# Second-layer rows of a gated graph network summed in place, relu fused, held block moved

**Profile.** The page is one execution under the profiler, slowest core; times in us unless marked ns, Lnnn a source line. Parts: engine busy times, 40 slices in busy tenths (PEclk is TensorE's granted clock), DMA queues, the critical chain, the costliest instruction groups (busy, mean ns, idle before and its releaser), DMA issues.

```text
span 1049.6 us, 10108 instructions
## 1 busy us (share of the span) xinstructions
PE 963.1 (92%) x4420; PEld 316.4 (30%) x4420; DVE 163.5 (16%) x244; ACT 115.8 (11%) x187; POOL 52.2 (5%) x67
## 2 busy tenths in 40 slices
PE   5777989999999999999999999999999999987932
PEld 1112323333333333333333333333333333322310
DVE  0000100200111110101111110102201012254553
ACT  1001100200100110011000110001200001232320
POOL 2000000000000000000000000000000000023333
PEclk9999999999999999999999999999999999998955
DMA  9999999999999999999799999999879999998000
GB/s 365 417 416 421 420 421 421 421 421 421 420 421 419 421 420 380 421 421 420 305 406 423 420 401 349 399 411 421 352 299 404 416 421 421 422 421 342 13 18 30
DMA packets 56908, 393.08 MB, mean 374 GB/s; under 512 B 6400, under 2 KB 8736, under 8 KB 9760
## 3 DMA queue, kind: packets, MB, share of 16 engines
q1 hardware_dynamic: 55440, 388.26, 90.0%
q0 software_dynamic: 1424, 4.17, 1.1%
HBM read 390.31 MB, written 2.10 MB: 374 GB/s over the span
## 4 chain that ended last, share of the span: by engine, by line
PE 75%; DMA 17%; DVE 3%; POOL 2%; issue 1%; SPq 1%; ACT 1%; POOLq 0%; DVEq 0%; ACTq 0%
PE shared_acc L556 36%; PE open_acc L547 17%; DMA ring<-adj_t 12%; PE nh_acc L547 4%; PE ni_acc L547 4%; PE r_acc L547 3%; PE z_acc L547 3%; PE shared_acc L547 2%; DMA held<-adj_t 2%; DMA out<-summed 2%; PE z_acc L634 2%; PE ni_acc L628 1%; POOL stats L518 1%; PE r_acc L625 1%; POOL summed L522 1%
## 5 line engine op out<-in xcount | busy, mean ns | idle before, releaser
L556 PE MATMUL shared_acc<-ring,xr 128*64 128x512 f32 x896 | 390.2, 592 | 2.0 <-DMA ring<-adj_t 2.0
L556 PE MATMUL shared_acc<-ring,hr 128*64 128x512 f32 x896 | 390.3, 593 | 0.0
L547 PE MATMUL open_acc<-ring,xr 128*64 128x512 f32 x896 | 208.9, 609 | 31.3 <-DMA ring<-adj_t 29.2
L556 PEld LDWEIGHTS shared_acc<-ring,xr 128*64 128x64 f32 x896 | 122.1, 137 | 253.8 <-issue 253.2
L556 PEld LDWEIGHTS shared_acc<-ring,hr 128*64 128x64 f32 x896 | 122.1, 137 | 0.0
L547 PEld LDWEIGHTS open_acc<-ring,xr 128*64 128x64 f32 x896 | 63.8, 139 | 169.9 <-issue 125.7
L547 PE MATMUL open_acc<-held,xr 128*64 128x512 f32 x256 | 58.0, 596 | 4.9 <-DMA held<-adj_t 4.9
L547 PE MATMUL open_acc<-ring,hr 128*64 128x512 f32 x224 | 50.4, 594 | 0.0
L547 PE MATMUL z_acc<-ring,hr 128*64 128x512 f32 x176 | 45.2, 592 | 0.0
L547 PE MATMUL r_acc<-ring,hr 128*64 128x512 f32 x176 | 45.2, 592 | 0.0
L399 DVE TENSOR_TENSOR gate_in<-open_acc,gate_in 64x512 f32<-64x512 f32 x16 | 10.2, 678 | 212.2 <-ACT gate_in L305 212.2
(11 more groups left out here) (84 smaller groups left out, 525.7 us busy)
## 6 DMA issues: line engine op xcount, KB each, us to landing
ring<-adj_t SPq DMA_DIRECT2D x336, 1024.0 KB, 16.2
held<-adj_t SPq DMA_DIRECT2D x32, 1024.0 KB, 17.7
xr<-x_rows SPq DMA_DIRECT2D x8, 256.0 KB, 20.9
x_keep<-x_pack POOLq DMA_DIRECT2D x8, 256.0 KB, 6.5
out<-summed POOLq DMA_DIRECT2D x7, 256.0 KB, 2.6
out<-summed SPq DMA_DIRECT2D x1, 256.0 KB, 2.2
squared<-wih_t POOLq DMA_DIRECT2D x2, 48.0 KB, 7.2
w_gate<-whh_t POOLq DMA_DIRECT2D x2, 48.0 KB, 7.0
```

The costliest lines, as they stand in the source:

```text
L547: done = pe.matmul(acc[h][own(t), :], rows_of[:, b.chunk, TQ * k + t, :], tile_of(b, k, t, h), start=first, stop=last)
L556: done = pe.matmul(shared_acc[h][own(z), :], rows_of[:, b.chunk, TQ * k + t, :], tile_of(b, k, t, h), start=first, stop=last)
```

**Timings so far.**

| | before |
|---|---|
| median of 3 executions | 1052.54 us (1050.76 to 1052.6) |
| profiled execution, its span | 1051.45 us, 1049.6 us |
| TensorE busy | 963.1 us (92%) |
| VectorE, ScalarE, GpSimd busy | 163.5, 115.8, 52.2 us |
| read from HBM | 390.31 MB |
| the chain that ended last | PE 75%, DMA 17%, DVE 3%, POOL 2% |

**Task.**

```python
def _ggc(x, adj, W, wih, whh, bih, bhh):
    m = adj @ (x @ W)
    gi = m @ wih.T + bih
    gh = x @ whh.T + bhh
    i_r, i_z, i_n = jnp.split(gi, 3, axis=-1)
    h_r, h_z, h_n = jnp.split(gh, 3, axis=-1)
    r = jax.nn.sigmoid(i_r + h_r)
    z = jax.nn.sigmoid(i_z + h_z)
    n = jnp.tanh(i_n + r * h_n)
    return (1.0 - z) * n + z * x
h = jax.nn.relu(_ggc(x, adj, W1, wih1, whh1, bih1, bhh1))
return jax.nn.relu(_ggc(h, adj, W2, wih2, whh2, bih2, bhh2))
...
x = _layernorm(x + _L0_gnn_ref(...), axis=-1)
```

**Modification.**

- The sum of a layer-2 row with x goes into that row's slice of `part`, its squares into that row's slice of `xr`, and its statistics into a slice of `stats` of their own. The wait of the sum on the previous row's store is gone, and so are the buffers `summed` and `squared`.
- The relu of layer 2 is no longer a ScalarE step: the mix writes `fresh`, the turn reads it, and the sum with x takes the larger of the turned value and zero on the way. The turn puts the chunks in row order, so that the sum reads its bank contiguously.
- In the last phase the held block, which closes row 7, comes fifth instead of eleventh; rows 5, 0, 2, 4 and 6 change their pairs of accumulators accordingly.

```diff
@@ -26,7 +26,7 @@
 
 
 PHASES = ["OOOOOOOD", "OOHOOOODS", "OOHOSOODS", "OSHOSEOEODS", "OSHSOESEODS", "OSHSESEOSEEDS", "OSHSESESESEDS",
-          "ESHSESESESEDSES", "EEEEEEEEEEH"]
+          "ESHSESESESEDSES", "EEEEHEEEEEE"]
 
 EARLY = [[], [], [],
          [(0, 1, "rz"), (0, 2, "rz")],
@@ -34,9 +34,9 @@
          [(0, 3, "rz"), (0, 4, "rz"), (2, 3, "n"), (2, 4, "n")],
          [(1, 4, "rz"), (1, 5, "rz"), (3, 4, "n"), (3, 5, "n")],
          [(0, 5, "open"), (2, 5, "rz"), (2, 6, "rz"), (4, 5, "n"), (4, 6, "n"), (0, 6, "rz")],
-         [(1, 6, "open"), (3, 6, "shared"), (1, 7, "open"), (3, 7, "shared"), (5, 6, "open"), (5, 7, "open"),
-          (0, 7, "shared"), (2, 7, "open"), (4, 7, "shared"), (6, 7, "open")]]
-LAST_H = "shared"
+         [(1, 6, "open"), (3, 6, "shared"), (1, 7, "open"), (3, 7, "shared"), (5, 6, "shared"), (5, 7, "shared"),
+          (0, 7, "open"), (2, 7, "shared"), (4, 7, "open"), (6, 7, "shared")]]
+LAST_H = "open"
 
 
 QUARTER, SHARED_QUARTER, GATES_LENGTH = 1.72, 3.43, 2.6
@@ -168,9 +168,7 @@
         work = sb("work", [P, HALF])
         new = sb("new", [P, HALF])
         fresh = sb("fresh", [P, HALF])
-        summed = sb("summed", [P, KT, D])
-        squared = sb("squared", [P, KT, D])
-        stats = sb("stats", [P, 4, KT])
+        stats = sb("stats", [P, NB, 4, KT])
         minus_half = sb("minus_half", [P, KT])
         w_gate = sb("w_gate", [P, 2, 3 * D])
         bias = sb("bias", [P, 2, 6])
@@ -178,8 +176,8 @@
         ident = sb("ident", [P, P])
 
 
-        w_mid = summed[0:D, 0:2, :]
-        wih = squared[0:D, 0:6, :].rearrange("i (l a) d -> i l (a d)", l=2)
+        w_mid = part[0:D, NB - 1, 0:2 * D].rearrange("i (l d) -> i l d", l=2)
+        wih = part[0:D, NB - 2, 0:6 * D].rearrange("i (l o) -> i l o", l=2)
 
         open_acc = [bank("open_acc0"), bank("open_acc1")]
         shared_acc = [bank("shared_acc0"), bank("shared_acc1")]
...
@@ -243,9 +241,17 @@
         def turned_bank(row):
             return z_acc if row.layer else ni_acc
 
-        def by_half(bank):
-
-            return bank[:, :].rearrange("p (j h d) -> p h j d", h=2, d=D)
+        def summed(row):
+
+            return part[:, row.q, :].rearrange("p (t d) -> p t d", d=D)
+
+        def squared(row):
+
+            return xr[:, row.q, :, :]
+
+        def by_row(bank):
+
+            return bank[:, :].rearrange("p (t d) -> p t d", d=D)
 
         def spread(column):
             return column.rearrange("p (t a) -> p t a", a=1).to_broadcast([P, KT, D])
...
@@ -337,15 +343,11 @@
 
             def relus(row):
                 act.wait_ge(new_ready, row.index + 1)
-                if row.index > NB:
-                    act.wait_ge(h_turned, row.index)
-                target = fresh[:, :] if row.layer else h_keep[:, row.q, :]
-                act.activation(target, work[:, :], ACT.Relu).then_inc(h_ready, 1)
+                act.activation(h_keep[:, row.q, :], work[:, :], ACT.Relu).then_inc(h_ready, 1)
 
             def keep_rows(row):
                 act.wait_ge(h_turned, row.index + 1)
-                act.activation(hr[:, row.q, :, :].rearrange("p (h j) d -> p h j d", h=2), by_half(turned_bank(row)),
-                               ACT.Copy).then_inc(hr_ready, 1)
...
@@ -362,7 +364,7 @@
                     sigmoids(what)
                 if step == TANH:
                     tanhs(what)
-                if step == RELU:
+                if step == RELU and what.layer == 0:
                     relus(what)
                 if step == KEEP:
                     keep_rows(what)
@@ -421,7 +423,7 @@
             def pre_tanh(row):
                 dve.wait_ge(gates_ready, 3 * row.index + 2)
                 dve.wait_ge(r_ready, row.index + 1)
-                if row.index:
+                if 0 < row.index <= NB:
                     dve.wait_ge(h_ready, row.index)
                 then_next(dve.scalar_tensor_tensor(out=work[:, :], in0=nh_acc[:, :], scalar=bias[:, row.layer, 5:6],
                                                    in1=r_gate[:, :], op0=ALU.add, op1=ALU.mult))
@@ -432,32 +434,32 @@
                 then_next(dve.tensor_tensor(work[:, :], v_of(row), new[:, :], ALU.subtract))
                 dve.wait_ge(z_gate_ready, row.index + 1)
                 then_next(dve.tensor_tensor(work[:, :], work[:, :], z_gate[:, :], ALU.mult))
-                dve.tensor_tensor(work[:, :], work[:, :], new[:, :], ALU.add).then_inc(new_ready, 1)
+                if row.index > NB:
+                    dve.wait_ge(h_turned, row.index)
+                dve.tensor_tensor((fresh if row.layer else work)[:, :], work[:, :], new[:, :], ALU.add).then_inc(new_ready, 1)
 
             def norm(row):
                 n = row.index - NB
                 dve.wait_ge(h_turned, row.index + 1)
-                if n:
-                    dve.wait_ge(stored[0], 16 * n)
-                dve.tensor_tensor(summed[:, :, :].rearrange("p (h j) d -> p h j d", h=2), by_half(turned_bank(row)),
-                                  xr[:, row.q, :, :].rearrange("p (h j) d -> p h j d", h=2), ALU.add).then_inc(h_taken, 1)
+                dve.scalar_tensor_tensor(out=summed(row), in0=by_row(turned_bank(row)), scalar=0.0, in1=xr[:, row.q, :, :],
+                                         op0=ALU.max, op1=ALU.add).then_inc(h_taken, 1)
                 dve.wait_ge(h_taken, n + 1)
-                dve.tensor_reduce(stats[:, 0, :], summed[:, :, :], AX.X, ALU.add).then_inc(mean_ready, 1)
+                dve.tensor_reduce(stats[:, n, 0, :], summed(row), AX.X, ALU.add).then_inc(mean_ready, 1)
 
             def scale(row):
                 n = row.index - NB
                 if row is rows[-1]:
                     dve.wait_ge(mean_ready, n + 1)
-                    then_next(dve.tensor_scalar(stats[:, 1, :], stats[:, 0, :], 1.0 / D, None, ALU.mult))
...
                 else:
                     dve.wait_ge(squares_ready, n + 1)
-                then_next(dve.tensor_reduce(stats[:, 2, :], squared[:, :, :], AX.X, ALU.add))
-                dve.tensor_scalar(stats[:, 3, :], stats[:, 2, :], 1.0 / D, EPS, ALU.mult, ALU.add).then_inc(var_ready, 1)
+                then_next(dve.tensor_reduce(stats[:, n, 2, :], squared(row), AX.X, ALU.add))
+                dve.tensor_scalar(stats[:, n, 3, :], stats[:, n, 2, :], 1.0 / D, EPS, ALU.mult, ALU.add).then_inc(var_ready, 1)
                 if row is rows[-1]:
                     dve.wait_ge(root_ready, n + 1)
-                    dve.tensor_tensor(summed[:, :, :], summed[:, :, :], spread(stats[:, 0, :]), ALU.mult).then_inc(norm_ready, 1)
+                    dve.tensor_tensor(summed(row), summed(row), spread(stats[:, n, 0, :]), ALU.mult).then_inc(norm_ready, 1)
 
             for at, n, step, what in steps:
                 if step == FLUSH:
...
@@ -638,13 +640,15 @@
             def turn(row):
                 if row.index == 0:
                     pe.wait_ge(ident_ready, 1)
-                pe.wait_ge(h_ready, row.index + 1)
                 if row.layer:
+                    pe.wait_ge(new_ready, row.index + 1)
                     pe.wait_ge(z_gate_ready, row.index + 1)
+                else:
+                    pe.wait_ge(h_ready, row.index + 1)
                 source = (fresh[:, :] if row.layer else h_keep[:, row.q, :]).rearrange("f (p j) -> f j p", j=JH)
-                bank = turned_bank(row)
+                turned = turned_bank(row)[:, :].rearrange("p (h j d) -> p h j d", h=2, d=D)
                 for j in range(JH):
-                    done = pe.transpose(bank[:, j * P:(j + 1) * P], source[:, j, :], ident[:, :])
+                    done = pe.transpose(turned[:, :, j, :], source[:, j, :], ident[:, :])
                 done.then_inc(h_turned, 1)
 
             def pe_steps(at):
```

More of the change, by code:

```diff
@@ L283, in _ @@
             sp.dma_start(out[last.q].rearrange("h p e -> p h e"),
-                         summed[:, :, :].rearrange("p (h j) d -> p h (j d)", h=2)).then_inc(stored[1], 16)
+                         summed(last).rearrange("p (h j) d -> p h (j d)", h=2)).then_inc(stored[1], 16)
             sp.wait_ge(stored[0], 16 * (NB - 1))
@@ L339, in relus @@
                 act.wait_ge(new_ready, row.index + 1)
-                if row.index > NB:
-                    act.wait_ge(h_turned, row.index)
-                target = fresh[:, :] if row.layer else h_keep[:, row.q, :]
-                act.activation(target, work[:, :], ACT.Relu).then_inc(h_ready, 1)
+                act.activation(h_keep[:, row.q, :], work[:, :], ACT.Relu).then_inc(h_ready, 1)
             def keep_rows(row):
                 act.wait_ge(h_turned, row.index + 1)
-                act.activation(hr[:, row.q, :, :].rearrange("p (h j) d -> p h j d", h=2), by_half(turned_bank(row)),
-                               ACT.Copy).then_inc(hr_ready, 1)
+                act.activation(hr[:, row.q, :, :], by_row(turned_bank(row)), ACT.Copy).then_inc(hr_ready, 1)
             for at, n, step, what in steps:
@@ L450, in scale @@
```

(24 more changed lines are left out.)

**After the run.** Change in run time: -2.6%.

The changed kernel takes 1024.61 us (median of 4 executions, 1024.31 to 1025.41), against 1052.0 us for the kernel before: a ratio of 0.9742, 95% interval 0.9725 to 0.9759. That is 27 us less. The profiled execution took 1024.38 us with a span of 1022.6 us.

What follows compares the result with a forecast made beforehand. After the last load, a chain of rows through the shared buffer `summed` bound the kernel. Stream end near 983, last z gate near 1001 and 15.7 us more gave a span of about 1017; predicted 1019 us, 1011 to 1028.

Steps and rivals of the forecast that it cites:

- The store wait bound the rows: Layer 2: each row's sum with x waits for the previous row's store; VectorE stood 40.0 us over seven rows.
- Half of the gain lies inside the stream: Stream: without z-gate stalls of about 2.1 and 6.5 us and some 3 us more, ends near 983, not 995.
- The relu was on the chain: Each second-layer row's chain: the change drops the 0.63 us ScalarE relu at no visible VectorE cost.
- 3 us of turn waits and slow matmuls: Inside the stream: turn waits and half-clock matmuls, some 3 us that the stream loses.
- The held block's place costs nothing, and brings nothing: Last phase: held block in the middle adds no work, delays ring releases by about 7 us, starves no DMA.
- a drained load queue: Six streamed blocks each land about 7 us later, 42 us in all, giving about 1056 us; chance of slower 0.01.
- A row behind the stream costs about 8 us: Behind the stream: z gate 2.0, sigmoid and tanh 1.3, mix 2.1, turn 1.1, sum 0.7, with gaps about 8 us.
- The last z gate to the end: From the last z gate on: 21.2 us before, less 4.9 store wait and 0.6 relu, 15.7 us remain.

**Why the prediction was right, and which term was too small.**

- **The store wait bound the rows: right, and the main cause.** The prediction said that each row's sum with x waited for the previous row's store, and the next z gate for that sum. This wait is the main cause of the 27 us. With the private slices alone (relu on ScalarE, held block last) the kernel took 1027.15 us against 1051.28 on the same chip: 24 of the 27 us. With only the wait put back into the changed kernel it took 1055.28 us, slower than before the change. VectorE's wait of 40.0 us on stores is absent from the trace after.
- **Half of the gain lies inside the stream: right.** The prediction had the stream of blocks end near 983 us instead of 995. It ends at 982.2; with the private slices alone it ended at 983.8. The z gates' stalls of 2.1 and 6.5 us are gone, and with them the slow matmuls behind the longer one: before, the granted clock from 960 to 980 us was 0.83 of full speed on average, after it is 1.00.
- **The relu was on the chain: right.** The prediction took 0.6 us for each row behind the stream. Fusing it made the kernel 3.0 us faster (1027.15 to 1024.12 with the held block last in both). In the traces of these two runs each row behind the stream is 0.65 us shorter between z gate and turn (5.41 to 4.76 us), and the stream ends 2.0 us earlier, because TensorE waits less for its turns there (0.3 us in all instead of 2.2); the prediction had that second part among its 3 us of turn waits and slow matmuls.
- **The held block's place costs nothing, and brings nothing: right.** The prediction feared a drained load queue only as the way to a slower kernel. With the block last again the changed kernel took 1024.12 us, with it in the middle 1024.61. The last load was issued 11.1 us later with it in the middle (960.7 us against 949.6), more than the 7 us that the prediction gave, but TensorE waited for no load.
- **A row behind the stream costs about 8 us: too small, the one term that was mis-sized.** The prediction had the last z gate start near 1001 us; it started at 1006.46, and nearly the whole miss (1024.6 instead of 1019) is there. From turn to turn a row took 9.3 us. The predicted row was z gate, sigmoid, tanh, mix, turn and sum. The r and n gate matmuls of the next row were left out, because before the change they ran while the store wait lasted (from 1022.7 to 1025.8 us, with the sum only at 1027.6). With that wait gone they stand between the turn and the z gate. The chain of waits after, one row (start, us, what; the lines left out are of 0.03 us or less):

```profile
992.80 1.13 PE z_acc L651 x4
993.92 1.91 PE r_acc L627 x4
995.83 0.73 PE ni_acc L630
...
996.57 0.42 PE ni_acc L630
...
997.00 1.03 PE z_acc L636 x4
...
998.06 0.56 ACT z_gate L338
...
998.64 0.72 ACT new L342
...
999.39 1.23 DVE work L434
...
1000.63 0.70 DVE work L436
...
1001.36 0.70 DVE fresh L439
```

  From the end of the turn (993.92) to the z gate (997.00) it is 3.1 us, in the next row 3.7 us (1002.86 to 1006.52). The prediction had 0.7 us there, the sum: 5.3 us too little over the two rows, against a last z gate that came 5.5 us late. The other terms about cancel: the first turn started 0.8 us late and the mix took 2.7 us instead of 2.1, while the z gate took 1.0 us instead of 2.0 and the second turn 0.75 instead of 1.1. With these matmuls issued ahead of the turn the rows shrank from 9.3 to 8.1 and 7.3 us and the kernel took 1022.16 us, so they were on the chain; part of what that frees goes to the first turn, which then waits for them, and to VectorE's mix, whose first two steps took 1.49 and 1.41 us instead of 0.69 while GpSimd's passes ran.
- **The last z gate to the end: right in size.** 15.7 us were predicted, 16.1 measured (1006.46 to 1022.6), but with some luck. The last z gate took 1.08 us where the 1.98 us of the kernel before had been carried over; that made up for 0.3 us lost in the mix's first step and 0.86 us in a small VectorE step, which both met a GpSimd pass.

What stays open: whether the held block's place or the fused relu makes the store wait cost 4 us more than in the kernel before (the first wait in the stream grew from 4.59 to 10.70 us, the other six did not), and how much of the changed kernel VectorE and GpSimd would give back without their overlap; neither was run.

**What to carry to other kernels.**

A buffer shared by consecutive rows can reach far: one wait on a store held a sum, the sum held a bank, and the bank held TensorE inside a stage that looked bound by matmuls and loads. When a long wait is taken away, list what ran under it, above all the in-order engine's next instructions, and add that to the new chain; it was free only as long as the wait was there. Judge a reordering by the trace of the kernel without the wait: here the move of the held block was worth nothing once the wait was gone, and what it does alone, with the wait in place, was not run.

**What was not expected of the hardware.**

In the changed kernel, whose rows run closer together, VectorE lost time beside GpSimd's passes in both of the last two rows. The mix's first step, 0.69 us alone, took 1.22 us in one and 1.01 us in the other, and a 128x8 step, which takes 0.17 us elsewhere, took 1.03 us. VectorE's and GpSimd's timelines after:

```profile
999.39 1.22 DVE L434 TENSOR_TENSOR work<-h_keep,new 128x512 f32<-128x512 f32 x1 [0.83 <-ACT new L342]
...
1014.04 1.03 DVE L453 TENSOR_SCALAR stats<-stats 128x8 f32<-128x8 f32 x1
```

```profile
999.01 1.04 POOL L515 TENSOR_TENSOR xr<-part 128x512 f32<-128x512 f32 x1
...
1014.00 1.04 POOL L524 TENSOR_TENSOR part<-part,stats 128x512 f32<-128x512 f32 x1
```

The Trainium skill (SBUF — State Buffer, "Who interferes with whom") says that a VectorE instruction with two SBUF inputs contends with a GpSimd instruction that reads SBUF, that the one which comes second is blocked until the first is done, and that reductions are spared. The traces agree: the mix's first step, with two operands in SBUF, did not end until 0.56 us after the pass it had met (1000.61 against 1000.05), and 0.54 us in the last row, so most of its work came after the pass. In a run with the relu back on ScalarE and the held block last, a reduction took its usual 0.69 us with 0.67 us of it beside such a pass. The 128x8 step ended at 1015.07, 0.03 us after the pass it had met, but it reads one tile, so the sentence on two inputs does not cover it, and no run here shows what held it.

Behind the stream the same four r matmuls took 1.98 and 1.86 us in the last two rows that took 1.03 us inside it. The granted clock while they ran was 0.50 and 0.54 of full speed, at or near the lower of its two levels of 1.2 and 2.4 GHz; TensorE had been idle 7.5 and 4.1 us before the turns ahead of them. From the turn's end to the z gate the r and n matmuls took 3.1 and 3.7 us, against 1.9 us (982.39 to 984.27) at the stream's end, so what the freed wait brought onto the chain came at 1.6 to 1.9 times its price in the stream.
